# Two cross-attention layers: the items written out, and the first layer's maxima transposed two score halves earlier

## The edit

The loops over items become 16 written-out items on every engine, with constants where registers were. In the first layer (the first entry of each pair) the maxima are transposed at step 6, behind the fourth score half, rather than at step 10, behind the sixth, and ScalarE copies them out at step 6 rather than 9. The second of the four chunks of the probabilities-times-values product goes from step 7 to 6, and the third from step 10 to 7, so that both stand behind the transposition. The half that has to wait for the copy is now the fifth instead of the seventh. The second layer's steps stay.

```diff
-TURN = (10, 6)
+TURN = (6, 6)
...
-PE_PV = ((3, 7, 10, 11), (3, 4, 7, 9))
+PE_PV = ((3, 6, 7, 11), (3, 4, 7, 9))
...
-ACT_TAKE, ACT_COPY, ACT_HI = ((9, 4), (10, 8), 15)
+ACT_TAKE, ACT_COPY, ACT_HI = ((6, 4), (10, 8), 15)
...
             def run(eng):
-                for layer in range(LAYERS):
-                    n0 = layer * B
-                    item(n0, layer, 0)
-                    if layer == 0:
-                        with eng.Fori(0, (B - 2) // 2) as pair:
-                            item(pair * 2 + 1, layer, 1)
-                            item(pair * 2 + 2, layer, 0)
-                    else:
-                        with eng.Fori(n0 + 1, n0 + B - 1) as n:
-                            item(n, layer, 0)
-                    item(n0 + B - 1, layer, 1)
+                for n in range(ITEMS):
+                    item(n, n // B, n % 2)
             return run
```

## The computation

```python
# per batch; heads split from 160 columns
q = x @ Wq; k, v = text @ Wk, text @ Wv; k_ip, v_ip = ip @ Wk_ip, ip @ Wv_ip
text_out = softmax(q_h @ k_h.T * scale) @ v_h
...
fused = q_h @ k_ip_h.T * scale + 0.5 * sem          # first layer; without sem in the second
ip_out = (softmax(fused) * mask) @ v_ip_h           # mask in the first layer only
out = (text_out + ip_out) @ Wout + bout + x
```

## Baseline

| | before |
|---|---|
| median of 3 runs (lowest, highest) | 847.88 us (846.98, 849.23) |
| profiled execution, its own time | 849.34 us |
| its span in the profile | 847.6 us |
| TensorE matmuls, busy | 798.0 us (94%) |
| VectorE, busy | 616.8 us (73%) |
| ScalarE, busy | 534.1 us (63%) |
| GpSimd, busy | 310.5 us (37%) |
| instructions | 21867 |

### Its profile

The page is one execution under the profiler, slowest core; times in us unless marked ns, Lnnn a source line. Parts: engine busy times, 40 slices in busy tenths (PEclk is TensorE's granted clock), DMA queues, the critical chain, the costliest instruction groups (busy, mean ns, idle before and its releaser), DMA issues.

```text
span 847.6 us, 21867 instructions
## 1 busy us (share of the span) xinstructions
PE 798.0 (94%) x5952; PEld 420.1 (50%) x5952; DVE 616.8 (73%) x1569; ACT 534.1 (63%) x1099; POOL 310.5 (37%) x789
## 2 busy tenths in 40 slices
PE   5999999779999989999899999999999999999996
PEld 3666766424454544555354545454444444444342
DVE  5444444578888877888788888877777777787771
ACT  2444443336777766677567767777777777777774
POOL 1222222225446453554456464523233232323221
PEclk9999999969999998999999999999999999999999
DMA  8999999953243432334333431334232232332310
GB/s 243 319 316 295 301 314 340 324 173 97 73 124 99 130 107 80 105 105 122 101 112 98 139 98 51 98 89 106 69 86 83 70 85 70 85 85 70 85 30 26
DMA packets 94329, 114.46 MB, mean 135 GB/s; under 512 B 8348, under 2 KB 73884, under 8 KB 94236
## 3 DMA queue, kind: packets, MB, share of 16 engines
q1 hardware_dynamic: 94260, 113.72, 44.9%
HBM read 59.80 MB, written 49.96 MB: 130 GB/s over the span
## 4 chain that ended last, share of the span: by engine, by line
PE 68%; issue 17%; DMA 5%; SPq 3%; POOL 3%; DVE 2%; ACT 2%; POOLq 0%; DVEq 0%; ACTq 0%
PE pv_bank L758 19%; PE by_key L740 19%; PE by_query L707 15%; PE by_key L745 6%; DMA qs<-mrow 5%; POOL probs L482 3%; PE pv_bank L768 2%; PE misc L796 2%; SPq L351 1%; PE by_key L775 1%; DVE probs L1105 1%; PE misc L787 1%; PE misc L814 1%; PE misc L815 1%; ACT probs L936 1%
## 5 line engine op out<-in xcount | busy, mean ns | idle before, releaser
L936 ACT ACTIVATE probs<-by_key 128x512 f32<-128x512 f32 x440 | 252.5, 590 | 35.9 <-PE by_key L740 32.6
L740 PE MATMUL by_key<-qs,ks 120*128 120x256 bf16 x1280 | 241.2, 276 | 25.8 <-DMA qs<-mrow 13.9
L707 PE MATMUL by_query<-ks,qs 96*128 96x512 bf16 x640 | 215.1, 388 | 3.9 <-DVE mx L1076 3.7
L758 PE MATMUL pv_bank<-probs,vtile 128*32 128x256 f32 x2560 | 197.5, 392 | 2.8 <-ACT probs L936 1.2
L740 PEld LDWEIGHTS by_key<-qs,ks 120*128 120x128 bf16 x1280 | 98.5, 98 | 197.1 <-ACT probs L936 51.1
L936 ACT ACTIVATE probs<-probs 128x512 f32<-128x512 f32 x200 | 116.9, 622 | 90.7 <-DVE probs L1105 90.7
L1079 DVE TENSOR_REDUCE mx<-by_query 128x2 f32<-128x870 f32 x160 | 168.9, 1056 | 0.0
L1068 DVE TENSOR_REDUCE mx<-by_query 128x2 f32<-128x154 f32 x320 | 100.7, 315 | 65.4 <-PE by_query L707 62.8
L525 POOL TENSOR_TENSOR weighed<-weighed,mask_sb 128x64 f32<-128x64 f32 x80 | 23.4, 293 | 306.7 <-DVE weighed L1089 306.7
L758 PEld LDWEIGHTS pv_bank<-probs,vtile 128*32 128x32 f32 x2560 | 55.4, 108 | 89.0 <-issue 74.2
L1076 DVE CUSTOM_DVE_ANT_0 fused<-by_query,ctx_sb 128x435 bf16<-128x435 f32 x160 | 92.0, 605 | 0.0
(11 more groups left out here) (117 smaller groups left out, 941.1 us busy)
## 6 DMA issues: line engine op xcount, KB each, us to landing
ks<-k_stack SPq DMA_DIRECT2D x80, 288.0 KB
k_stack<-probs SPq DMA_DIRECT2D x48, 384.0 KB, 4.4
qs<-q_stack SPq DMA_DIRECT2D x80, 144.0 KB
sem_k_dram<-probs SPq DMA_DIRECT2D x16, 512.0 KB, 4.6
sem_k<-sem_k_dram SPq DMA_DIRECT2D x12, 512.0 KB, 4.9
k_stack<-probs SPq DMA_DIRECT2D x48, 96.0 KB, 3.5
q_stack<-probs SPq DMA_DIRECT2D x24, 192.0 KB, 2.3
q_stack<-q_parts SPq DMA_DIRECT2D x24, 192.0 KB, 2.8
```

What stands on the lines that cost most here:

```text
L707: mm = pe.matmul(by_query_bank[j % 2][:, t, :], qs[0:MROW, g, j, t * P:(t + 1) * P], ks[0:MROW, g, j, :], start=True, stop=True)
L740: mm = pe.matmul(o[:, c * S:(c + 1) * S], ks[0:KROWS, g, j, k * P:(k + 1) * P], qs[0:KROWS, g, j, :], start=(not here or c == 0), stop=not ...
L758: mm = pe.matmul(pv_bank[VW * j:VW * (j + 1), 0:S], vtile[:, g, c, j, :], probs[:, (HG * g + j) % RING, c * S:(c + 1) * S], start=(c == 0) ...
L936: act.activation(place, src, ACT.Exp, scale=SCALE).then_inc(probs_ready.sem, 1)
```

## Forecast, written ahead of the run

TensorE, busy nearly all the time in both layers, was taken to set the pace. From 847.9 us, 8 us for the back edges and 5 us for the DMA waits came off: 835 us, 8 times in 10 between 827 and 845.

## On the chip

The edit hardly moved the run time (-0.49%).

The kernel after takes 844.85 us (median of 6 runs, 843.55 to 845.31), the kernel before in the same comparison 848.56 us (846.98 to 850.84): a ratio of 0.9951, 95% interval 0.9933 to 0.9968. It is faster by 3.7 us, where some 13 us were forecast.

What follows compares the result with a forecast made beforehand.

Steps and rivals of the forecast that it cites:

- The back edges: First layer's loop: writing the items out removes TensorE's idle time and lowered clock at two places, 8 us for both.
- The fear of stalls at each written-out boundary: Longer code stalls at written-out boundaries: 13 more stalls at 4 us, less the 13 us won, 887 us; slower 0.09.
- The second layer's loop: Second layer's back edges: no such loss of TensorE time seen there, so nothing counted for writing them out.
- The DMA wait: TensorE's waits for the stored maxima, 9.6 us in 15 places, all go; half returns as other waits, leaving 5 us.
- The new waits at the transposition: First layer: half of the 9.6 us returns as waits for GpSimd's split and VectorE's bank-freeing addition.
- the margin at step 6: GpSimd's split to fifth score half: about 0.5 us after extra TensorE work, nearly nothing in a group without it.
- 85 to 90% for VectorE: VectorE's busy share in most of the profile windows cited; it feeds both the split and the addition freeing the bank.

## Review

### Why the prediction was half right

**The main cause.** The kernel became faster because the items were written out: that alone took it from 848.99 to 838.99 us. It became faster by only 3.7 us because the earlier transposition took 5.9 us of these back (844.85 us with both); alone, with the loops kept, it made the kernel slower, 855.19 us.

**The back edges, forecast at 8 us.** Right in mechanism, and a little small: the two first-layer items that held a back edge fell from 50.6 and 49.1 us to 45.0, which is 9.7 us. At such an edge of the kernel before ScalarE rested (timeline; the bracket is the idle time before and what ended it):

```profile
317.37 0.60 ACT L943 ACTIVATE probs<-by_key 128x512 f32<-128x512 f32 x1 [2.96 <-issue]
...
318.02 0.39 PE L740 MATMUL by_key<-qs,ks 120*128 120x256 bf16 x2 [2.09 <-ACT probs L943]
```

Nothing that the profile shows held ScalarE for 2.96 us; TensorE then waited 2.09 us for it, and in the next 10 us its granted clock was 0.71, that is, part of the time at the lower of its two levels. Written out, the gap and the low clock are both gone; how the 9.7 us divide between them was not measured. The Trainium skill says in "Runtime: NRT & Kernel Launch", under "Instruction fetch mechanics", that a taken branch out of the fetched window makes the engine wait for its instructions. The ScalarE gap, present only at the two back edges of the first layer (2.96 and 3.00 us), agrees, though no record here shows the fetch itself. The second layer's loop has back edges without such a gap; why those are cheap stays open. The fear of stalls at each written-out boundary, 887 us, did not come true: apart from the first item of each layer, the written-out items of a layer all took the same time within 0.11 us.

**The second layer's loop, forecast at nothing.** Nearly right: on average 0.2 us for a looped item, about 1 us in all.

**The DMA wait, forecast to leave a gain of 5 us.** This is the step that failed. The prediction took the wait of TensorE for the stored maxima (9.6 us in 15 places, from 210 to 530 us) to be time that TensorE would get back, and allowed half of it for new waits. The waits did go: a single one of 0.2 us is left. But in three groups of five (the plain ones, without a projection) the first chunk of the probabilities-times-values product starts 3.28 us after the seventh score half, before and after the change, since VectorE needs that long for two additions, the last head's maxima and the weighing, and the chunk waits for the weighing. TensorE waited 0.64 us for the DMA at the start of a group and then arrived at this chunk as VectorE had just finished; now it starts at once and waits for VectorE instead. The gain of removing the wait was therefore about zero. That VectorE was the one in the way is shown by taking about 0.8 us of maxima out of its chain: the kernel with the early transposition then fell from 844.85 to 830.58 us, the one with the late transposition only from 838.99 to 834.44, so that the early one became the better.

**The new waits at the transposition, forecast as half of 9.6 us.** The mechanism was right, and the size near: the margin at step 6 is nothing in a group without extra work, and there the transposition waits, as far as the rows tell, for GpSimd's split of the maxima (in two of three such groups) or for VectorE's addition of the third score half, half 2 (in the other). The wait makes the stretch from the values chunk to the next seventh half 5.56 us instead of 5.34, so a plain group takes 8.84 us instead of 8.62; an item takes 45.72 us instead of 45.00, and eight times that difference is 5.8 us, next to the 5.9 us measured. The cost met no gain, so this half of the change made the kernel slower.

**Luck.** That 844.85 us still lies just inside the stated range, 827 to 845 us, is luck: the loops gave back 10.0 us where 8 were forecast. With 8, the loss of 5.9 us would have ended at 845.8 us. The prediction's 85 to 90% for VectorE is that of most undisturbed windows from 300 to 440 us; of the four windows printed, one has it.

### What to carry to other kernels

A wait that is listed under one releaser is worth only the time until the next thing that the same engine must wait for, further down its program; before taking it away, follow the engine to its next semaphore and read in the trace when that one was ready. Here the second wait's releaser ended 0.10 us before it was needed, and one look at that row would have set the gain to zero. Changes made together should be timed one by one: the written-out items alone would have given 839 us.

### What the runs showed of the hardware that was not expected

The order of matmul runs in TensorE's stream changed their cost without any wait. With the transposition between two values chunks of eight matmul records the three took 0.57 + 0.22 + 0.57 = 1.36 us; with the transposition ahead, behind a score half with its semantic products, and the two chunks in a row they took 0.13 + 1.00 = 1.13 us. In a group in which TensorE never waited, the whole group took 9.48 us for the first order and 9.25 us for the second. A back edge cost 4.0 and 5.5 us in the first layer's loop of two items and on average about 0.2 us in the second layer's loop of one.
